# Self-attention by block products: order of the weighted-value casts, token order in DRAM, and two chunks to a weighted sum

## The diff under test

ScalarE no longer casts weights of the next pair in `follow` at T4 and B22; `weighted` casts four of them, two behind each of the first two pairs of weighted values. TensorE weighs two chunks at a time into neighbouring columns of the same PSUM banks, so a projection has four weighings where it had seven; `o_hi` and `o_lo` have three slots. In DRAM, the rows before and after self-attention have two positions innermost, which makes the operand copies and the sums of block products run along memory, and every store or load of rows in the token stages becomes two. The first two of each 32 columns (not the first 4 of each 64) are left out of the Q products; the causal mask is reordered through DRAM.

```diff
-                        right = b[:, o, :, CK * k + (0 if pr == KV else CK // LEN):CK * k + CK]
+                        right = b[:, o, :, CK * k:CK * k + CK]
+                        if pr != KV:
+                            right = right.rearrange("p c (h t) -> p c h t", t=32)[:, :, :, FIRSTS:32]
...
-            def weigh(G, hp, c):
-                if c == 0:
+            def weigh(G, hp, chunks):
+                if chunks[0] == 0:
...
+                for c in chunks:
+                    for q in range(4):
+                        at = slice(32 * q, 32 * q + 32)
+                        mm = pe.matmul(banks[:, (0 if ends_half(G) else 1) + q, 64 * (c % 2):64 * (c % 2) + 64], val[at, c, :],
+                                       probs_of(G, hp)[at, :, c, :], start=True, stop=True)
                 mm.then_inc(pv_ok, 1)
...
                 for c in range(NC):
-                    if c + 1 < NC:
-                        weigh(G, hp, c + 1)
-                    elif ends_half(G) and hp == 0:
-                        weigh(G, 1, 0)
+                    if c % 2 and c + 1 < NC:
+                        weigh(G, hp, TWOS[(c + 1) // 2])
+                    elif c + 1 == NC and ends_half(G) and hp == 0:
+                        weigh(G, 1, TWOS[0])
...
                 elif o in (B21, T3):
                     cast_head(*owner, o - B21)
-                elif not last:
-                    cast_weight(n + 2)
-                if owner and o == B22 and not last:
-                    cast_weight(n + 3)
-                    cast_weight(n + 4)
...
-            def weighted(G, hp):
+            def weighted(G, hp, following=None):
...
+                for i, chunks in enumerate(TWOS):
+                    act.wait_ge(pv_ok, len(TWOS) * nth[G, hp] + i + 1)
+                    for c in chunks:
+                        n = NC * nth[G, hp] + c
+                        nc.scalar.copy(o_hi[:, :, n % 3, :].rearrange("p j (b t) -> p j b t", b=4), mixed(G)[c % 2]).then_inc(o_hi_ok, 1)
+                    if following is not None and i < 2:
+                        cast_weight(following + 2 * i)
+                        cast_weight(following + 2 * i + 1)
...
-                dst = dst.rearrange("p c (l b) -> p c b l", b=LEN)
...
+                if pr != KV:
+                    dst = dst.rearrange("p c (h t) -> p (c h) t", t=32)[:, :, FIRSTS:32]
                 v.tensor_tensor(dst, src, held, ALU.add).then_inc(comb_ok, 1)
...
             def low_weighted(G, hp, c):
                 n = NC * nth[G, hp] + c
-                dve.wait_ge(o_hi_ok, n + 1)
+                dve.wait_ge(o_hi_ok, NC * nth[G, hp] + min(c // 2 * 2 + 2, NC))
...
-                    sp.dma_start(xnew[0:S, :], io["x4"][t + 2]).then_inc(ld_x, 16)
+                    for l in range(2):
+                        sp.dma_start(xnew[HS * l:HS * l + HS, :], io["x4"][t + 2, l]).then_inc(ld_x, 16)
...
-    rows_t = nc.dram_tensor("rows", [S, B, ROW], F32).ap()
-    x4_t = nc.dram_tensor("x4", [S, B, D], F32).ap()
+    rows_t = nc.dram_tensor("rows", [S // 2, B, 2, ROW], F32).ap()
+    x4_t = nc.dram_tensor("x4", [S // 2, B, 2, D], F32).ap()
+    causal_t = nc.dram_tensor("causal_t", [4, B, 2, 32], F32).ap()
```

More of the change, by code:

```diff
@@ L33 @@
 KT = D // P
+HS = S // 2
 HD = 32
@@ L304, in body @@
                 if not first and t == -1:
-                    sp.wait_ge(ld_x, 16)
+                    sp.wait_ge(ld_x, 32)
                     load_keys(0, 0)
@@ L338, in body @@
                 if on(0):
-                    sp.dma_start(xcur[0:S, :], io["x1" if first else "x4"][t]).then_inc(ld_xc, 16)
+                    for l in range(2):
+                        src = io["x1"][t, HS * l:HS * l + HS] if first else io["x4"][t, l]
+                        sp.dma_start(xcur[HS * l:HS * l + HS, :], src).then_inc(ld_xc, 16)
                 if first and on(-1):
                     sp.wait_ge(row_ok, w.next(row_ok))
-                    sp.dma_start(io["rows"][t - 1][:, 0:D], row[0:S, 0, :]).then_inc(stored, 16)
+                    for l in range(2):
+                        sp.dma_start(io["rows"][t - 1, l][:, 0:D], row[HS * l:HS * l + HS, 0, :]).then_inc(stored, 16)
                 if on(1):
@@ L359, in body @@
                     sp.wait_ge(z_row_ok, w.next(z_row_ok))
-                    sp.dma_start(io["rows"][t - 2][:, D:D + BOT + 2], z_row[0:S, :]).then_inc(z_stored, 16)
+                    for l in range(2):
+                        sp.dma_start(io["rows"][t - 2, l][:, D:D + BOT + 2], z_row[HS * l:HS * l + HS, :]).then_inc(z_stored, 16)
                 if first and on(2):
@@ L613, in queries @@
                         else:
-                            pe.wait_ge(ld_x, w.next(ld_x, 16))
+                            pe.wait_ge(ld_x, w.next(ld_x, 32))
                         turn_half(wide[:, 0, :], xnew, h).then_inc(turn_ok, 1)
@@ L868, in heads @@
                     dve.wait_ge(z_ok, w.next(z_ok))
-                    dve.wait_ge(z_stored, w.next(z_stored, 16))
+                    dve.wait_ge(z_stored, w.next(z_stored, 32))
                     v.tensor_copy(z_row[0:S, 0:BOT], turned[0:S, m % 2, TJ * S:TJ * S + BOT])
@@ L909, in tokens @@
                     if first and on(-2):
-                        dve.wait_ge(stored, w.next(stored, 16))
+                        dve.wait_ge(stored, w.next(stored, 32))
                     normed(row[:, (t - 1) % ROWS, :], attn, 1, x2_ok)
@@ L920, in tokens @@
                 if on(0) and n == 19:
-                    dve.wait_ge(ld_xc, w.next(ld_xc, 16))
+                    dve.wait_ge(ld_xc, w.next(ld_xc, 32))
                 if on(0) and n == 23:
@@ L1121, in _ @@
                 v.memset(qaug[BOT:BOT + 1, :], 1.0)
-                dve.sem_inc(z_stored, 16)
+                dve.sem_inc(z_stored, 32)
             else:
@@ L1126, in _ @@
             for written in (stored, z_stored) if first else (stored,):
-                dve.wait_ge(written, w.next(written, 16))
+                dve.wait_ge(written, w.next(written, 32 if first else 16))
 def self_attention(nc, io, sem, stale):
@@ L1139, in self_attention @@
     LEN = 16
-    LATER = LEN - 1
+    LATER, FIRSTS = LEN - 1, 2
+    TWOS = [tuple(range(c, min(c + 2, NC))) for c in range(0, NC, 2)]
     NV = TH // 2
@@ L1221, in mixed @@
             first = 0 if ends_half(G) else 1
-            return banks[:, first:first + 4, 0:2 * 32].rearrange("p b (j t) -> p j b t", j=2)
+            return [banks[:, first:first + 4, 64 * i:64 * i + 64].rearrange("p b (j t) -> p j b t", j=2) for i in range(2)]
         ident, causal = io["ident_sb"], sb("causal", [P, 32])
@@ L1245, in self_attention @@
         kept = sb("kept", [P, 2, NV])
-        probsT = sb("probsT", [P, 2, 2, NC, 32])
-        o_hi, o_lo = sb("o_hi", [P, 2, 2, P], F32R), sb("o_lo", [P, 2, 2, P], F32R)
+        probsT = sb("probsT", [P, 2, NC, 32])
+        o_hi, o_lo = sb("o_hi", [P, 2, 3, P], F32R), sb("o_lo", [P, 2, 3, P], F32R)
         wvu = sb("wvu", [2 * BOT, D])
@@ L1251, in self_attention @@
         late = sb("late", [P, D])
-        ones = kT[:, 0:P]
+        ones, mask_in = kT[:, 0:P], kT[:, 2 * P:2 * P + 32]
         z = qT[:, 0, :].rearrange("p (m n) -> p m n", n=BOT)
@@ L1262, in heads_of, with probs_of @@
             return tuple(x[:].rearrange("p (j n) -> p j n", j=2) for x in (hi, lo))
+        def probs_of(G, hp):
+            return kept[:, 0, :].rearrange("p (j c t) -> p j c t", j=2, c=NC) if ends_half(G) and hp else probsT[:]
         def weight_source(G, pr):
@@ L1269, in diffs @@
         def diffs(half, c):
-            flat = probsT[:, 0, :, :, :].rearrange("p j c t -> p (j c t)")
             if half:
-                spots = {T1: dif[:, 0, :], T3: dif[:, 0, :], T2: dif[:, 1, :], T4: flat[:, 0:4 * CK]}
+                spots = {T1: dif[:, 0, :], T3: dif[:, 0, :], T2: dif[:, 1, :], T4: dif[:, 0, :]}
             else:
@@ L1290, in operand_place @@
                 dst = tuple(x[:, 4 * CK * n:4 * CK * n + 4 * CK] for x in (part_hi, part_lo))
-            return tuple(x.rearrange("p (k b l) -> p k b l", k=HALF_KT, b=LEN) for x in dst)
+            return tuple(x.rearrange("p (k n) -> p k n", k=HALF_KT) for x in dst)
         def operand_source(half, c, o):
             t = quarters(half, c)
-            src = {B11: t[0][0], B21: t[1][0], B22: t[1][1]}[o] if o in (B11, B21, B22) else diffs(half, c)[o]
-            return src.rearrange("p k (l b) -> p k b l", b=LEN)
+            return {B11: t[0][0], B21: t[1][0], B22: t[1][1]}[o] if o in (B11, B21, B22) else diffs(half, c)[o]
         ld_gate, log_ok, mean_ok, tanh_ok, arg_gate, tanh2_ok = (
@@ L1321, in _ @@
         def _(sp):
-            rows = io["rows_t"].rearrange("(h c l) b n -> h c (l b) n", h=2, l=8)
-            blocks = io["rows_t"].rearrange("(c l) b n -> (l b) c n", l=8)
-            x4 = io["x4_t"].rearrange("(h c l) b n -> h c (l b) n", h=2, l=8)
+            rows = io["rows_t"].rearrange("(h c m) b l n -> h c (m b l) n", h=2, m=4)
```

(90 more changed lines are left out.)

## The computation

```python
def _L1_attn_ref(tokens, weight_qkv, weight_proj):
    SEQ, BATCH, HIDDEN = (512, 1, 1024)
    NUM_HEADS, NUM_KV_HEADS, HEAD_DIM = (32, 8, 128)
    Q_PER_GROUP = NUM_HEADS // NUM_KV_HEADS
    S, B, H = tokens.shape
    scale = 1.0 / HEAD_DIM ** 0.5
    qkv = jnp.einsum('sbh,ph->sbp', tokens, weight_qkv)
    qkv = qkv.reshape(S, B, NUM_KV_HEADS, Q_PER_GROUP + 2, HEAD_DIM)
    q = qkv[:, :, :, :Q_PER_GROUP, :].reshape(S, B, NUM_HEADS, HEAD_DIM)
    k = qkv[:, :, :, Q_PER_GROUP, :]
    v = qkv[:, :, :, Q_PER_GROUP + 1, :]
    ...
    scores = jnp.einsum('bhsd,bhtd->bhst', q, k) * scale
    causal = jnp.tril(jnp.ones((S, S), dtype=bool))
    scores = jnp.where(causal, scores, jnp.finfo(scores.dtype).min)
    attn = jax.nn.softmax(scores, axis=-1)
    out = jnp.einsum('bhst,bhtd->bhsd', attn, v)
    out = out.transpose(2, 0, 1, 3).reshape(S, B, NUM_HEADS * HEAD_DIM)
    return jnp.einsum('sbe,he->sbh', out, weight_proj)
```

## The kernel as it stood

| What | Value |
|---|---|
| median of 3 executions | 3562.96 us (3561.53 to 3563.6) |
| the profiled execution | 3565.95 us, its span 3564.2 us |
| granted TensorE clock, mean of the span | 0.926 |
| busy, share of span: TensorE, its weight loads | 87%, 72% |
| busy: VectorE, ScalarE, GpSimd | 58%, 45%, 32% |
| weighing, L1614 on TensorE: busy, idle just before it | 108.9 us, 264.2 us |
| TensorE busy, 900 to 1915 us of the span | 859.60 of 1015 us |

### Its profile

How to read it: one execution, slowest core, us unless ns; L and a number is a source line. 1 busy time by engine, 2 the same in 40 slices (tenths; PEclk the granted TensorE clock), 3 DMA queues, 4 the chain that set the end, 5 groups by cost and what they waited for, 6 DMA issues and landing times. The chain is left out here.

```text
span 3564.2 us, 69902 instructions
## 1 busy us (share of the span) xinstructions
PE 3101.2 (87%) x26232; PEld 2573.5 (72%) x26232; DVE 2059.1 (58%) x4937; ACT 1621.5 (45%) x4162; POOL 1145.7 (32%) x1023
## 2 busy tenths in 40 slices
PE   6999999965988988888878888988898969999997
PEld 4888888743766767777657776867676758888886
DVE  6788888856434444444444343434343557888886
ACT  3777787845232222222213222222222167887774
POOL 3222222222543344425416444453435200101101
PEclk9999999975989999989898899989899989999999
DMA  9777777630122112212234111111112285566651
GB/s 280 192 191 190 187 185 185 174 93 28 42 65 75 57 53 80 87 44 67 75 137 188 48 54 66 49 64 54 66 42 72 105 230 144 140 158 159 154 142 44
DMA packets 233103, 397.94 MB, mean 112 GB/s; under 512 B 31185, under 2 KB 160817, under 8 KB 232258
## 3 DMA queue, kind: packets, MB, share of 16 engines
q1 hardware_dynamic: 229312, 391.27, 38.9%
q10 hardware_dynamic: 3458, 2.20, 0.2%
HBM read 296.97 MB, written 96.42 MB: 110 GB/s over the span
## 5 line engine op out<-in xcount | busy, mean ns | idle before, releaser
L1444 POOL TENSOR_TENSOR sa_r_lo<-sa_raw,sa_r_hi 128x512 fp32r<-128x512 f32 (+1 forms) x304 | 462.5, 1521 | 987.5 <-ACT sa_r_hi L1731 908.6
L750 ACT ACTIVATE L_probs<-L_masked,L_least 112x375 f32<-112x375 f32 x1024 | 628.1, 615 | 78.8 <-DVE L_least L879 74.7
L879 DVE CUSTOM_DVE_ANT_0 L_masked<-L_scores,L_nmask 112x375 f32<-112x375 f32 x1024 | 553.0, 544 | 169.7 <-PE L_scores L483 133.0
L488 PEld LDWEIGHTS L_turned<-ident_sb,L_probs 112*125 112x125 f32 x3072 | 455.0, 189 | 106.8 <-issue 47.9
L488 PE MATMUL L_turned<-ident_sb,L_probs 112*125 112x112 f32 x3072 | 524.1, 279 | 7.0 <-ACT L_probsT L745 4.0
L1579 PE MATMUL sa_banks<-both_hi,sa_r_hi 128*128 128x420 f32 (+1 forms) x1344 | 492.0, 366 | 23.0 <-DVE both_lo L1905 11.8
L1966 DVE TENSOR_TENSOR sa_acc<-sa_acc,sa_banks 128x512 f32<-128x512 f32 x448 | 307.2, 687 | 346.4 <-PE sa_banks L1633 345.1
L1579 PE MATMUL sa_banks<-both_lo,sa_r_hi 128*128 128x420 f32 (+1 forms) x1344 | 485.0, 361 | 0.0
L1579 PE MATMUL sa_banks<-both_hi,sa_r_lo 128*128 128x420 f32 (+1 forms) x1344 | 484.4, 360 | 0.0
L483 PE MATMUL L_scores<-L_krep,L_qrep 128*112 128x376 f32 x1024 | 416.4, 407 | 6.9 <-DMA L_qrep<-query_parts 5.0
L745 ACT COPY L_probsT<-L_turned 125x336 f32<-125x336 f32 x768 | 337.5, 440 | 174.4 <-PE L_turned L488 167.1
(11 more groups left out here) (318 smaller groups left out, 5623.8 us busy)
## 6 DMA issues: line engine op xcount, KB each, us to landing
L_qrep<-query_parts SPq DMA_DIRECT2D x256, 224.0 KB, 6.2
sa_raw<-in_wqkvU_dram SPq DMA_DIRECT2D x192, 256.0 KB, 3.3
L_krep<-ctx_parts SPq DMA_DIRECT2D x256, 188.0 KB, 4.2
sa_raw<-in_wprojU_dram SPq DMA_DIRECT2D x128, 256.0 KB, 3.0
query_parts<-L_qT_hi SPq DMA_DIRECT2D x64, 224.0 KB, 8.4
query_parts<-L_qT_lo SPq DMA_DIRECT2D x64, 224.0 KB, 9.3
L_xcur<-x SPq DMA_DIRECT2D x32, 448.0 KB, 4.9
L_val<-in_ctx_dram SPq DMA_DIRECT2D x64, 187.5 KB
```

Of the source, the lines that this page charges most:

```text
L488: mm = pe.transpose(turned[0:TC, m % 2, S * j:S * j + S], probs[0:S, m % 4, TC * j:TC * j + TC], ident[0:S, 0:S])
L750: nc.scalar.activation(probs[0:S, e % 4, :], masked[0:S, e % 4, :], ACT.Exp, bias=least[0:S, e:e + 1], scale=-1.0, accum_out=rsum[0:S, e:e ...
L879: v.tensor_tensor_reduce(out=masked[0:S, n % 4, :], in0=scores[0:S, (NH * t + n) % 3, 0:T], in1=nmask[0:S, :], scale=1.0, scalar=HUGE, op0 ...
L1444: p.tensor_tensor(lo, src, hi.bitcast(F32), ALU.subtract).then_inc(done, 1)
```

## A guess before measuring

TensorE was taken to pace self-attention, losing most at output projection starts. Idle time 165 us, clock 80 and joined weighings 35 made 280 us together, giving 3,280 us, range 3,225 to 3,345.

## Timing with the edit

Change in run time: -8.0%.

The changed kernel takes 3279.6 us (3277.49 to 3282.03), against 3563.28 us for the kernel before in the same comparison: a ratio of 0.9201, 95% interval 0.9185 to 0.9217. The prediction had 3,280 us.

What follows compares the result with a forecast made beforehand.

Steps and rivals of the forecast that it cites:

- The idle term: At 30 ordinary output projection starts, TensorE's wait falls from 6.8 to 1.3 us: 5.5 us each, 165 us.
- the gain in TensorE's own work: TensorE in self-attention: 80 us from matmuls no longer at a lower clock, 35 us from joined weighings.
- Lost clock: Behind the wait at projection starts, matmuls at a lower clock take 6.0 instead of 3.36 us: 2.65 each, 80 us.
- Pairing the weighings: In 32 projections, three of seven weighings joined to their neighbour, saving 0.36 us of issue each: 35 us.
- The token order in DRAM: Contiguous operand copies give back a few us; split row transfers cost SyncE issues expected off the path.
- The doubled row transfers: Row transfers split in two cost SyncE issues, expected off the path.
- The rival: Second weight cast, waiting for GpSimd, returns the idle time two chunks later; split transfers delay token stages: about 3,580 us; slower 0.03.

## Looking back

### Why the prediction was right, and which terms were off

**The main cause is the order of ScalarE's casts.** Before, ScalarE cast weights for the next block products ahead of the first weighted values of a projection; those weight casts wait for GpSimd, and TensorE waited for ScalarE. With the order alone put back in the changed kernel it took 3531.5 us, a ratio of 0.989 to the kernel before, against 0.920 with the new order: 6.9% of the time, 245 us. The same exchange with one chunk to a weighing gave the same 6.9% (0.997 against 0.928). The Trainium skill (PSUM — Partial Sum Buffer, Engine vs sequencer instructions) says that ScalarE's queue is strict FIFO (first in, first out). The trace agrees: before, the cast of the weighted values stood at 1694.09 us, 7.6 us after they were weighed, directly behind these three weight casts:

```profile
1689.22 0.62 ACT L1731 CAST sa_r_hi<-sa_mid 128x512 fp32r<-128x512 f32 x1 [4.10 <-issue]
1693.05 0.62 ACT L1731 CAST sa_r_hi<-sa_mid 128x512 fp32r<-128x512 f32 x1 [3.21 <-POOL sa_mid L1460]
1693.57 0.61 ACT L1731 CAST sa_r_hi<-sa_raw 128x512 fp32r<-128x512 f32 x1
```

**The idle term was too small, the gain in TensorE's own work too large, and the two errors nearly cancelled, which was luck.** The forecast gain was 280 us and the measured one 284. Between the two traces TensorE's idle time in the self-attention stage fell from 283 to 78 us, 205 us where the prediction had 165. Its busy time there fell from 1704.0 to 1625.6 us, 78 us where the prediction had 115 for clock and joints together. The stage also begins 6.5 us earlier, and what follows it takes some 2.5 us more.

**The idle term.** The prediction took 6.8 us of idle time at each of 30 starts and left 1.3 us of it. The trace has 28 such starts, 14 of 6.3 to 6.8 us and 14 of 10.0 to 11.2 us; 236.8 us together before and 29.8 us after (28 of about 1.06 us), so 207 us. Its sample was of the short kind. The total of the waits for the low part, 255 us in 32 waits, has a mean of 8 us, although it also holds four waits of about 1 us and the 20.5 us at the end of the first half. What makes a start long differs between the halves, and in both it is GpSimd that comes late to the weights. At the seven long starts of the first half GpSimd waited 3.2 to 4.1 us for weights to arrive before it could add them, as here:

```profile
1510.61 1.26 POOL L1456 TENSOR_TENSOR sa_mid<-sa_raw 128x512 f32<-128x512 f32 x1 [3.44 <-DMA sa_raw<-in_wqkvU_dram]
```

At the seven of the second half it waited for no transfer; it first split a weight for another part of the kernel (`expert`, 1.04 and 2.34 us). In the changed kernel GpSimd still waits for such transfers at starts of the first half, up to 3.1 us, but nothing in the projection's start stands behind it.

**Lost clock: right in kind, 63 us and not 80.** The prediction put 2.65 us a start on matmuls at a lower clock behind the wait, read from one start. In the kernel before, the granted clock was 1.00 up to the wait, 0.50 at its end and for 3.2 to 6.6 us of work behind it, and 1.00 again. The Trainium skill (TensorE: Matmul & The Clock Gate, What's actually happening) names two levels, 2.4 GHz for a busy and 1.2 GHz for an idle TensorE. The trace agrees: 1.00 and 0.50 are the only levels in it. Keeping TensorE at work through every wait of the kernel before, with matmuls that nobody reads, and changing nothing else, brought 3501.1 us against 3564.5: 63 us, or 2.3 us a start, although the waits were as long as ever. After the changed kernel's 1.06 us of idle time the granted clock was 1.00. The prediction had also called it only probable that so short a wait keeps the clock; it does here at all 28 ordinary starts, and slow stretches are left only around the ends of the halves and at one wait of 4 us for a weight.

**Pairing the weighings: right.** The prediction gave 35 us for three joints saved in each of 32 projections. With one chunk to a weighing again, the changed kernel took 3315.2 us; by the ratios (0.928 against 0.920, and 0.997 against 0.989 with the old order) pairing is worth 0.8%, 30 us. It is not what shortened the waits, which stayed at 1.11 us without it.

**The token order in DRAM: about even, but not for the reason given.** The prediction expected a few us back and no cost on the path. Alone it gave a ratio of 0.997, some 10 us faster, which hides two larger parts. The Q products cost more: 364 ns on average instead of 357, 20 us over the stage, a term that the prediction did not have. Against it, with the token order alone TensorE was idle 20 us less in the stage, and the first block product started 7.7 us earlier (866.4 against 874.1 us). VectorE's sums of block products fell from 903 to 595 ns; how much of the idle time that alone gave back was not tried. The Trainium skill (SBUF — State Buffer, Door 1: The DMA port swizzle) says that each access that crosses into a new 16-byte line pays a penalty. The trace agrees in direction for VectorE, whose results lay 64 bytes apart before and lie in runs of 30 columns now. The doubled row transfers cost little: from the last projection to the end it is 706.2 us in the changed kernel instead of 703.8.

The order (245 us), pairing (30) and the token order (10) make 285 us, and 8.0% of 3563 us is 285 us. As steps from one kernel to the other they must; what the runs show is that the order is worth the same 6.9% with and without pairing, and pairing the same 0.8% under either order. Inside the order, two traces divide it: with the old order put back in the changed kernel, TensorE was idle 190 us longer in the stage and busy 66 us longer for the same instructions, which is close to the 63 us that keeping it busy gave back. These two terms make 256 us, and the medians of the two kernels are 252 us apart (3531.5 and 3279.6). The 245 us come from ratios, as the kernel before took 3570.4 us in one comparison and 3563.3 in the other.

The rival, that the idle time would come back two chunks later because a weight cast holds up the second pair, did not occur: in the changed kernel TensorE waits for weighted values at the starts alone (1.06 to 1.26 us) and for 21.5 us at the end of the first half, which was 20.5 us before.

### What to carry to other kernels

When an engine that feeds TensorE works off several duties in order, put the one that TensorE waits for next ahead of those that are needed a projection later, above all when the later ones wait for a third engine. Count the starts and look at the spread of their waits before one of them is multiplied, since two kinds hid behind one line here. An idle stretch long enough to lower the granted clock costs more than itself: here 2.3 us on top of 6.3 to 11.2 us.

### What was not expected of the hardware

The Q products of 420 columns took 365 ns on average instead of 357 (second of their three passes), with the same number of columns, when the columns came in 14 runs of 30 instead of 7 runs of 60; with the token order alone it was 364 ns. Whether the length of the runs or their position in memory is the cause was not tried. And TensorE that computed throughout a wait, with results that nobody read, finished the whole kernel 63 us sooner than one that rested.
